# B's bf16 parts as upper halves of fp32 words, and three pieces of a scan kernel at other steps

## What was changed

- `dbl` gets two buffers, and `parts` and `rest` go. The bf16 part of a number is the upper half of its fp32 word: `upper()` views the tile as bf16 and takes every second element. POOL only subtracts, in place: `split_mid` takes the upper halves off 64 rows, `split_low` off 32 of these again. Both casts go. PE's broadcast matmuls read `upper(dbl)`, which has a step of two elements.
- As rows 0 to 63 are now overwritten, the transposes of B and the write of C read the third copy, rows 64 to 95.
- ACT's copy into `dbl` now waits for what read the buffer two phases earlier: B's transposes, the `dt` projection, the write of C, and the last broadcast matmul.
- The output projection is due at steps 13 and 15 of the even phase (before: 15 and step 4 of the odd one), z's transposes at step 11 (before 13), z's norm at step 7 (before 8).
- The eight scalings of `r = 6` and of `r = 7` are done in three units (6 to 8, and 9 to 11) instead of four (6 to 9, and 9 to 12).

```diff
-TURN, TAIL0, TAIL1, TOKENS = (0, 13), (0, 15), (1, 4), (1, 15)
-STATS_Z, POW_Z, NORM_Z = (0, 1), (0, 3), (0, 8)
+TURN, TAIL0, TAIL1, TOKENS = (0, 11), (0, 13), (0, 15), (1, 15)
+STATS_Z, POW_Z, NORM_Z = (0, 1), (0, 3), (0, 7)
...
-W_ACT = {2: [(-2, 4), (-1, 4)], 4: [(0, 2), (1, 2), (2, 2), (3, 2)], 6: [(6, 3), (7, 1), (8, 2), (9, 2)], 7: [(9, 2), (10, 2), (11, 2), (12, 2)]}
+W_ACT = {2: [(-2, 4), (-1, 4)], 4: [(0, 2), (1, 2), (2, 2), (3, 2)], 6: [(6, 3), (7, 2), (8, 3)], 7: [(9, 3), (10, 3), (11, 2)]}
...
-        parts = [sb(f"parts{j}", [K2, TC], BF16) for j in range(2)]
-        rest = sb("rest", [64, TC])
...
-        dbl = sb("dbl", [XR, TC])
+        dbl = [sb(f"dbl{j}", [XR, TC]) for j in range(2)]
...
+        def upper(tile):
+
+
+            return tile.bitcast(BF16).rearrange("p (t two) -> p t two", two=2)[:, :, 1]
...
-                sp.dma_start(c_rows[m % 2], dbl[NS:2 * NS, :]).then_inc(c_written, 16)
+                sp.dma_start(c_rows[m % 2], dbl[m % 2][64 + NS:K2, :]).then_inc(c_written, 16)
...
-                    mm = turned(m[0:TP, j * NS:(j + 1) * NS], dbl[0:NS, j * TP:(j + 1) * TP], NS)
+                    mm = pe.matmul(m[0:TP, j * NS:(j + 1) * NS], dbl[p % 2][64:64 + NS, j * TP:(j + 1) * TP],
+                                   ident[64:64 + NS, 64:64 + NS], start=True, stop=True, is_transpose=True, skip_group_check=True)
...
-                    pe.matmul(g[:, 0:TC], pick[:, 2 * r, :], parts[p % 2][:], start=True, stop=True)
-                    pe.matmul(g[:, BANK:UC], pick[:, 2 * r + 1, :], parts[p % 2][:],
+                    pe.matmul(g[:, 0:TC], pick[:, 2 * r, :], upper(dbl[p % 2][0:K2, :]), start=True, stop=True)
+                    pe.matmul(g[:, BANK:UC], pick[:, 2 * r + 1, :], upper(dbl[p % 2][0:K2, :]),
                               start=True, stop=True).then_inc(b_filled, 1)
...
-                if p > 0:
-                    act.wait_ge(job_filled, filled_at("bt", p - 1, 0))
-                    act.wait_ge(c_written, 16 * p)
-                    act.wait_ge(parts_ready, p)
+                if p > 1:
+                    act.wait_ge(job_filled, filled_at("bt", p - 2, 0))
+                    act.wait_ge(job_filled, filled_at("dt", p - 2, 1))
+                    act.wait_ge(c_written, 16 * (p - 1))
+                    act.wait_ge(b_filled, UNITS * (p - 1))
...
-            def split_high(p):
+            def split_mid(p):
 
 
                 wait_drained(pool, "xproj", p, 0)
-                if p > 1:
-                    pool.wait_ge(b_filled, UNITS * (p - 1))
-                pool.tensor_copy(parts[p % 2][:], dbl[0:K2, :]).then_inc(part_step, 1)
-                pool.wait_ge(part_step, 3 * p + 1)
-                pool.tensor_tensor(rest[0:64, :], dbl[0:64, :], parts[p % 2][0:64, :],
-                                   ALU.subtract).then_inc(part_step, 1)
+                src = dbl[p % 2][0:64, :]
+                pool.tensor_tensor(src, src, upper(src), ALU.subtract).then_inc(part_step, 1)
 
             def split_low(p):
 
-                pool.wait_ge(part_step, 3 * p + 2)
-                pool.tensor_copy(parts[p % 2][0:64, :], rest[0:64, :]).then_inc(part_step, 1)
-                pool.wait_ge(part_step, 3 * p + 3)
-                pool.tensor_tensor(parts[p % 2][0:32, :], rest[0:32, :], parts[p % 2][0:32, :],
-                                   ALU.subtract).then_inc(parts_ready, 1)
+                pool.wait_ge(part_step, p + 1)
+                src = dbl[p % 2][0:32, :]
+                pool.tensor_tensor(src, src, upper(src), ALU.subtract).then_inc(parts_ready, 1)
```

More of the change, by code:

```diff
@@ L383, in dt_proj @@
                 m = bank("dt", p, db)
-                pe.matmul(m[:, 0:TC], dtw[DT0:XR, p % 2, db * 128:(db + 1) * 128], dbl[DT0:XR, :],
+                pe.matmul(m[:, 0:TC], dtw[DT0:XR, p % 2, db * 128:(db + 1) * 128], dbl[p % 2][DT0:XR, :],
                           start=True, stop=True).then_inc(job_filled, 1)
@@ L577, in xproj @@
             def xproj(p):
-                if p > 0:
-                    act.wait_ge(job_filled, filled_at("bt", p - 1, 0))
-                    act.wait_ge(c_written, 16 * p)
-                    act.wait_ge(parts_ready, p)
+                if p > 1:
[3 more added lines that the diff above has]
+                    act.wait_ge(b_filled, UNITS * (p - 1))
                 m = bank("xproj", p, 0)
-                act.activation(dbl[:], m[0:XR, 0:TC], ACT.Copy).then_inc(drained[bank_of("xproj", p, 0)], 1)
+                act.activation(dbl[p % 2][:], m[0:XR, 0:TC], ACT.Copy).then_inc(drained[bank_of("xproj", p, 0)], 1)
             def softplus(p, db):
@@ L839, in _ @@
             make_u(0, 1)
-            split_high(0)
+            split_mid(0)
             split_low(0)
@@ L854, in _ @@
                     if front and k == PARTS:
-                        split_high(m + 1)
+                        split_mid(m + 1)
                     if front and k == PARTS + 1:
```

## What the kernel has to compute

```python
xi, z  = split(x @ in_proj.T)
xc     = silu(conv1d(xi, 4 taps) + conv_b)          # 256 channels
dt, B, C = split(xc @ x_proj.T, [8, 24])             # 8 + 16 + 16 rows
delta  = softplus(dt @ dt_w.T + dt_b)
h_t    = exp(delta * A) * h_{t-1} + delta * B_t * xc_t   # 16 states per channel
y      = sum_n h_t[n] * C_t[n] + xc * D
out    = (y * silu(z)) @ out_proj.T                 # forward and backward, halved, added
```

## Where the time went without the edit

| | us |
|---|---|
| median of 3 runs | 3362.46 (3361.16 to 3363.02) |
| the profiled execution, its own time | 3360.51 |
| its span, first to last instruction | 3358.7 |
| busy: DVE / POOL / ACT / PE | 3036.3 / 3029.3 / 3016.1 / 2958.6 |
| largest group: POOL `times_c`, 1024 of 2.310 us | 2343.9 |
| second: DVE scan, 1024 of 2.251 us | 2274.8 |

### Profiler output for the unedited kernel

One profiled execution on the slowest core, in us unless ns is written; L12 is line 12 of the kernel. 1 busy time (PEld: TensorE's weight loads), 2 busy tenths in 40 slices (PEclk: granted clock), 3 DMA queues, 4 the chain that ended last, 5 costly groups with the idle time before them and its releaser, 6 DMA issues.

```text
span 3358.7 us, 53415 instructions
## 1 busy us (share of the span) xinstructions
PE 2958.6 (88%) x18304; PEld 2258.6 (67%) x18304; DVE 3036.3 (90%) x2455; ACT 3016.1 (90%) x5633; POOL 3029.3 (90%) x1957
## 2 busy tenths in 40 slices
PE   5889889899898998898898989988988989999885
PEld 3666766676666766667666667666666666676664
DVE  4999999999999999999999999999999999999995
ACT  4999999999999999899999999999999899899994
POOL 3899999999998999999899998999899999899996
PEclk9999999999999999999999999999999999999998
DMA  2222222222222232222222222222222222222221
GB/s 80 91 75 95 91 85 89 81 89 95 89 88 88 75 99 91 86 92 80 86 92 94 83 88 80 96 88 89 89 85 84 94 89 88 83 81 95 84 88 45
DMA packets 102209, 290.54 MB, mean 87 GB/s; under 512 B 11371, under 2 KB 36150, under 8 KB 101942
## 3 DMA queue, kind: packets, MB, share of 16 engines
q1 hardware_dynamic: 101942, 287.12, 26.1%
HBM read 276.84 MB, written 10.24 MB: 85 GB/s over the span
## 4 chain that ended last, share of the span: by engine, by line
PE 26%; POOL 23%; DVE 18%; ACT 17%; issue 15%; DVEq 0%; SPq 0%; POOLq 0%; DMA 0%; ACTq 0%
POOL hc L820 13%; DVE hc L932 10%; PE g_ps L328 7%; PE y_ps L328 7%; DVE g_ps L919 7%; ACT da L672 6%; ACT w L618 5%; PE m_ps L370 3%; PE m_ps L361 3%; ACT L659 3%; POOL u L797 2%; PE m_ps L422 2%; POOL rstd L765 2%; POOL s L832 1%; POOL s L830 1%
## 5 line engine op out<-in xcount | busy, mean ns | idle before, releaser
L820 POOL TENSOR_TENSOR hc<-hc,c_all 128x1000 f32<-128x1000 f32 x1024 | 2343.9, 2310 | 220.0 <-DVE hc L932 209.9
L932 DVE TENSOR_TENSOR_SCAN hc<-da,g_ps 128x1012 f32<-128x1012 f32 x1024 | 2274.8, 2251 | 119.4 <-PE g_ps L328 30.6
L672 ACT ACTIVATE da<-delta,a_neg 128x498 f32<-128x498 f32 x2048 | 1330.3, 698 | 2.1 <-DVE hc L932 1.7
L328 PEld LDWEIGHTS y_ps<-ident,hc 128*125 128x125 f32 x8192 | 1061.7, 197 | 289.5 <-issue 173.7
L328 PE MATMUL y_ps<-ident,hc 128*125 128x128 f32 x8192 | 1136.0, 284 | 50.6 <-POOL hc L820 50.5
L618 ACT ACTIVATE w<-ut,bt 125x256 f32<-125x256 f32 x2048 | 898.3, 496 | 0.9 <-issue 0.2
L328 PE MATMUL g_ps<-ident,w 125*128 125x125 f32 x4096 | 582.5, 289 | 288.5 <-DVE hc L932 204.1
L328 PEld LDWEIGHTS g_ps<-ident,w 125*128 125x128 f32 x4096 | 481.4, 150 | 343.0 <-DVE hc L932 284.6
L919 DVE TENSOR_TENSOR g_ps<-u,g_ps 128x1000 f32<-128x1000 f32 x512 | 608.6, 1189 | 99.3 <-PE g_ps L447 98.6
L361 PE MATMUL m_ps<-zt,convw 128*128 128x500 f32 x1024 | 473.6, 584 | 0.7 <-ACT zt L556 0.7
L361 PEld LDWEIGHTS m_ps<-zt,convw 128*128 128x128 f32 x1024 | 189.2, 190 | 147.9 <-issue 120.8
(11 more groups left out here) (61 smaller groups left out, 2277.4 us busy)
## 6 DMA issues: line engine op xcount, KB each, us to landing
c_all<-c_rows SPq DMA_DIRECT2D x512, 500.0 KB, 3.5
xin<-x_t SPq DMA_DIRECT2D x32, 375.0 KB, 7.5
out<-out_sb SPq DMA_DIRECT2D x32, 250.0 KB
c_rows<-dbl SPq DMA_DIRECT2D x64, 31.2 KB, 1.6
c_all<-f_conv_w SPq DMA_DIRECT2D x1, 512.0 KB
c_all<-b_conv_w SPq DMA_DIRECT2D x1, 512.0 KB
hc<-f_in_w SPq DMA_DIRECT2D x1, 128.0 KB
inw<-f_in_w SPq DMA_DIRECT2D x1, 128.0 KB
```

Of the source, the lines that this page charges most:

```text
L328: return pe.matmul(dst, src, ident[0:rows, 0:rows], start=first, stop=last, is_transpose=True, skip_group_check=True)
L672: op = act.activation(states(da[n % RING])[j].rearrange("p (s t) -> p s t", s=SC)[:, :, 1:T], steps, ACT.Exp, scale=a_neg[:, p % 2, db, 2 ...
L820: pool.tensor_tensor(hc, hc, c_all[:, pair % CRING], ALU.mult).then_inc(hc_ready, 1)
L932: dve.tensor_tensor_scan(h[n % HRING][:, 0:UC], da[n % RING][:], g_ps[n % 2][:, 0:UC], 0.0, ALU.mult, ALU.add).then_inc(scanned, 1)
```

## On the chip

Change in run time: -2.8%.

The changed kernel takes 3269.38 us (median, 3268.93 to 3269.85) against 3362.74 for the one before in the same comparison: a ratio of 0.9723, 95% interval 0.9706 to 0.974. That is 93 us less; 3271 was forecast. The profiled execution took 3269.0, its span is 3267.2, 91.5 shorter than before.

The account below looks back on a forecast made before the run. Bound by waits of DVE, the busiest engine, for broadcast matmuls, statistics and scans. 59 + 33 + 0 = 92 us off the profiled 3360.5 gives 3268.5, plus 2.0 for the median: 3271, range 3252 to 3292 (0.58).

Parts of the forecast that it names:

- What bounds it: DVE, busiest at 90%, waits for broadcast matmuls (2.0 a pair), for the residual before the statistics (1.8), and in scans for PE.
- unit 6: Odd phase, step 4: without the output projection, DVE's wait for the broadcast matmuls falls from 2.18 to 0.2, gaining 59 us.
- the even phase as the pattern: Even phase, same steps without output projection: 2.30 from the gates' last load to the second broadcast matmul's end.
- Casts out of POOL: POOL's splits lose their casts; in odd phases the statistics' wait falls from 1.8 to 0.7, gaining 33 us (28 to 38).
- my lower bound: POOL's subtraction with a stepped operand: at least 1.132, the price of fp32 less packed bf16; upper bound 1.242.
- the 0.1 that I took off for `add_z`: Odd phase, POOL's saving of 1.2 counted as 1.1, as `add_z` has less air without the wait at step 6.
- Into the four scans: Even phase, steps 11 to 15: output projection and z's turn move in; 1.0 of waiting for 1.09, gain nothing.
- PE's layout: Even phase, steps 11 to 15: fill 14 need not wait for scalings; a 1.0 wait before scan 15 behind the projection.
- the decays: ACT's decays come 0.8 to 1.3 later; at least 3 of 4.6 lead left; without that cover up to 40 us lost.
- the copy of u: Four-scans rival, steps 11 to 15: output projection waits for ACT's copy out of its bank; rival 3292 to 3324, chance 0.16.
- Scalings: Even phase, fill 14: scalings end one unit earlier, so it need not wait for them; scan 14's wait goes.
- Broadcast matmuls: PE's matmuls reading with a step of two: still 0.22 apart, cost 0; at half speed 0.22 more per matmul.

Follow-up runs that it names:

- the two halves run alone: Kernel before with only the new step table: 3317.5 us, ratio 0.9868; changed kernel with the old step table, so only the split is new: 3326.6, ratio 0.9897.
- the kernel with the tile of zeros: Changed kernel with POOL's subtractions in place, second operands from zeros: upper halves of another tile, then a whole fp32 tile; B not split; 3276.3 us, one run.
- the kernel with one norm instruction: Changed kernel with the norm of z in one ACT instruction over 512 columns instead of four over 128: 3262.1 us, ratio 0.9704.
- the projection at step 11: Changed kernel with the first part of the output projection at step 11 of the even phase instead of 13: 3231.0 us, ratio 0.961.
- the later statistics: Changed kernel with the projection's first part at step 11 and also DVE's statistics of the residual at step 13 instead of 12: 3215.1 us, ratio 0.9562.

## Looking back

### Why the prediction was right, point by point

**What bounds it** held: three waits of DVE. Those of unit 6 and of the statistics are independent of each other, as the two halves run alone show; the third, before scans 14 and 15, is tied to unit 6 by the place of the projection.

**Unit 6.** Forecast from 2.18 to 0.2, 59 us. Measured 0.31, 56 us. Taking the even phase as the pattern gave 2.30 where 2.32 came out. Left out were the 0.11 from the matmul's end to the product's start.

**Casts out of POOL.** Forecast 33 us, measured 39. The term mis-sized is the subtraction: 1.01 where 1.19 was taken, below my lower bound, and the sentence that nothing below 1.132 had a reason is refuted. My bounds were those of operands from two tiles; here the second operand is part of the first. The path was right: 2 x 1.78 - 2 x 1.01 = 1.54, less the 0.21 that POOL now waits for DVE's scan, is 1.33 a pair, 40 over 30 pairs. With both subtractions at 1.24, in the kernel with the tile of zeros, 54.4 falls to 29.6 - 7.7 = 21.9, a gain of 33. By my sum 1.24 would have given 29, so the 0.1 that I took off for `add_z` was not needed either.

The Trainium skill's rule (GPSIMD Engine Reference, Performance pitfalls for Q7 kernels) puts its extra cost only above a step of 8 bytes. The runs show no extra of that size at 4 bytes, but not the packed price either that I took from it: the stepped operand of another tile costs 1.242, the packed one 1.135. Here the measurement decides; neither price is the 1.01.

**Into the four scans.** Forecast nothing, measured 15 us lost: scans 14 and 15 waited 34 us over the pairs and now 49. PE's layout was right, 0.9 for 1.0 laid out, as the kernel with one norm instruction shows. The step that failed is the one on ACT: I looked only at the decays, three units ahead, and said that DVE does not notice. For the decays that held: in the pair shown, that of scan 14 is done 3.0 before the scan. But the last scalings of r = 7 and the copy of u stand in the same queue, later by two scalings and z's copy, and PE waits for both: fill 14, which I said need not wait for scalings, waits 0.21 for them, and the projection's loads wait 0.36 for the copy of u. It costs 0.8 in the pair shown, 0.7 on average. I had named the copy of u among the rivals, without a price.

**Scalings.** Counted in the layout as a fill that need not wait; their own price, had they stayed, was not worked out. It is 59 us, of which some 28 go with falls of PE's clock.

**Broadcast matmuls.** 0 was right: 1611.77 to 1611.99, 0.22 apart as before, a matmul 388 ns for 379. The Trainium skill's rule in SBUF — State Buffer (Door 1: The DMA port swizzle), that a reader keeps its full rate while two accesses or more fall into one 16-byte line, agrees with the 0.22.

So the 92 came out as a sum of 56, 39 and -15, and 10 more that were not in it: 6 before scan 8 of even phases and 4.5 of the scans' busy time. The mechanism was right in two terms of three. That the total came within 2 us is luck: the errors of -3, +6, -15 and +10 cancel.

### What to carry to other kernels

When four engines are all busy for nine tenths, look for the waits of the busiest one that come once per period, and fill the places where another engine is idle with the work that stands in the way elsewhere: the same two microseconds of PE cost 2 at one step, 1 at another and nothing at a third. When work is moved on an in-order engine, follow every item behind it that somebody waits for, not only the most frequent one.

### What the runs showed of the hardware

A GpSimd subtraction of 500 elements a partition whose second operand is the upper half of its first takes 1.01 us; with a packed bf16 operand of another tile 1.135; with an fp32 one, or upper halves out of another tile, 1.24.

The wait before scan 8 of even phases (the earlier trace rows shows 1.44 of it; it goes up to 1.6) comes in exactly those pairs in which PE's clock is granted at 1.2 GHz just then: 9 pairs before, 6 after, 14 with one norm instruction, 13 with the projection at step 11, 15 with the later statistics, and in none of the others. Where the falls lie was different in every kernel here, and with it the sum of this wait, between 5.9 and 21.0 us. So an edit can gain or lose some us at a step that it does not touch. That the two halves of the change gave more together than their sum because of it is only argued: no run held the falls in place, and the waits before scans 14 and 15 went the other way.
